# A graph layer with a gated expert mixture on one core: a shorter gate chain, the norm's shift on GpSimd, and two groups combined by TensorE alone

**Trace summary.** One profiled execution on the slowest core, in us unless ns is written; L12 is line 12 of the kernel. 1 busy time (PEld: TensorE's weight loads), 2 busy tenths in 40 slices (PEclk: granted clock), 3 DMA queues, 4 the chain that ended last, 5 costly groups with the idle time before them and its releaser, 6 DMA issues.

```text
span 1656.4 us, 19276 instructions
## 1 busy us (share of the span) xinstructions
PE 1256.0 (76%) x4676; PEld 787.4 (48%) x4676; DVE 1150.9 (69%) x3598; ACT 493.5 (30%) x975; POOL 1120.6 (68%) x1166
## 2 busy tenths in 40 slices
PE   0006975599999878777777877797299999999944
PEld 0004732255556544444444444475276666666733
DVE  7985456888899689999789999875821123223667
ACT  0003511222221434444444444332341222232232
POOL 2777777777777677777777777770177777777540
PEclk9999965699999869999979999957569999999967
DMA  6000120000000233333333333366012122222148
GB/s 161 9 2 21 57 65 2 2 2 3 2 2 3 58 102 105 103 105 106 104 104 104 105 104 104 106 92 128 15 12 73 36 48 62 76 50 48 28 85 261
DMA packets 98458, 109.85 MB, mean 66 GB/s; under 512 B 41634, under 2 KB 81724, under 8 KB 98364
## 3 DMA queue, kind: packets, MB, share of 16 engines
q0 software_dynamic: 43520, 62.08, 16.8%
q1 hardware_dynamic: 41708, 42.01, 7.8%
q10 hardware_dynamic: 13136, 4.69, 1.1%
HBM read 85.66 MB, written 23.03 MB: 66 GB/s over the span
## 4 chain that ended last, share of the span: by engine, by line
PE 57%; DVE 21%; DMA 8%; issue 5%; ACT 5%; POOL 3%; DVEq 1%; ACTq 0%; POOLq 0%
PE bank L915 11%; PE bank L969 10%; PE bank L980 10%; DMA RT<-table,POSI 7%; PE bank L887 5%; PE bank L877 5%; PE bank L896 4%; ACT RT L669 3%; POOL RT L549 2%; PE bank L855 2%; PE bank L819 2%; PE bank L817 1%; DVE RR L1339 1%; DVE RR L1075 1%; DVE RR L1338 1%
## 5 line engine op out<-in xcount | busy, mean ns | idle before, releaser
L549 POOL DMA_INDIRECT RT<-table,POSI x440 | 422.6, 960 | 142.0 <-PE bank L915 78.6
L537 POOL DMA_INDIRECT recs<-RS,POSI x392 | 389.4, 993 | 156.0 <-issue 123.7
L915 PE MATMUL bank<-RT 128*128 128x256 f32 x880 | 328.1, 466 | 105.0 <-ACT RT L669 52.9
L669 ACT ACTIVATE RT<-RR,RS 128x128 f32<-128x128 f16 x440 | 229.5, 525 | 328.3 <-PE bank L915 324.5
L563 POOL DMA_INDIRECT RR<-table,SRCSI x256 | 247.4, 966 | 81.3 <-issue 81.3
L915 PEld LDWEIGHTS bank<-RT 128*128 128x128 f32 x880 | 162.4, 217 | 232.7 <-ACT RT L669 147.7
L1338 DVE TENSOR_SCALAR RR<-iota,K,VAL 128x256 f16<-128x256 f16 x516 | 184.5, 358 | 10.3 <-PE bank L877 8.1
L1339 DVE TENSOR_SCALAR RR<-iota,K,KI 128x256 f16<-128x256 f16 x516 | 190.1, 369 | 0.0
L969 PE MATMUL bank<-XN,RQ 128*128 128x512 f32 (+1 forms) x448 | 183.1, 564 | 5.2 <-ACT RT L709 4.7
L980 PE MATMUL bank<-RQ,RT 128*128 128x256 f32 x800 | 177.7, 381 | 0.0
L980 PEld LDWEIGHTS bank<-RQ,RT 128*128 128x128 f32 x800 | 152.6, 191 | 29.7 <-issue 9.3
(11 more groups left out here) (384 smaller groups left out, 1680.7 us busy)
## 6 DMA issues: line engine op xcount, KB each, us to landing
RT<-table,POSI POOLq DMA_INDIRECT x440, 2.8
recs<-RS,POSI POOLq DMA_INDIRECT x392, 2.1
y_dram<-ring_n SPq DMA_DIRECT2D x20, 256.0 KB, 2.2
y_dram<-ring_t SPq DMA_DIRECT2D x20, 256.0 KB, 2.2
RQ<-in_L_ffn_W SPq DMA_DIRECT2D x2, 2048.0 KB, 11.7
RR<-table,SRCSI POOLq DMA_INDIRECT x256, 2.4
RQ<-y_dram SPq DMA_DIRECT2D x8, 512.0 KB, 8.9
RR<-y_dram SPq DMA_DIRECT2D x8, 512.0 KB, 10.0
```

What stands on the lines that cost most here:

```text
L537: gp.indirect_dma_start(recs, at_index(POSI, c), REC[:, c, :], None).then_inc(scattered[h], 16)
L549: gp.indirect_dma_start(ROWS[j % 16], None, table1, at_index(POSI, j)).then_inc(slot[j % 16], 16)
L669: act.activation(SW[j % 8], of_chunk[j // BUNCH % 2][:, :, j % BUNCH], ACT.Copy, scale=REC[:, j:j + 1, 2]).then_inc(sw_ready, 1)
L915: mm(B[j // 2 % 4][:, 0:D], SW[j % 8], ROWS[j % 16], start=(j % 2 == 0), stop=(j % 2 == 1)).then_inc(seg_done, 1)
```

**Old kernel.**

- median of three runs: 1659.23 us
- the profiled execution, its own time: 1658.19 us
- its span: 1656.4 us
- busy: PE, DVE, POOL, ACT: 1256.0, 1150.9, 1120.6, 493.5 us
- chain that ended last, by engine: PE 57%, DVE 21%, DMA 8%, issue 5%, ACT 5%, POOL 3%

**Reference program.**

```python
# norm over nodes
mean = jnp.mean(agg, axis=0)
var = jnp.mean(jnp.square(agg - mean), axis=0)
y = jnp.tanh((agg - mean) * jax.lax.rsqrt(var + BN_EPS) * gamma + beta)
...
# gates and experts; h, e (edge scores) from x @ W_gat
e_max = jax.ops.segment_max(e, dst, num_segments=M)
ee = jnp.exp(e - e_max[dst])
alpha = ee / (jax.ops.segment_sum(ee, dst, num_segments=M)[dst] + 1e-16)
agg = jax.ops.segment_sum(h[src] * alpha[:, :, None], dst, num_segments=M).reshape(M, 16) + b_gat
scores = _layernorm(agg, ln_gamma, ln_beta).reshape(M, HEADS, NUM_EXPERTS).mean(1)
topk_s, topk_i = jax.lax.top_k(scores, 2)
w = jax.nn.softmax(topk_s, axis=-1)
for ei in range(NUM_EXPERTS):
    g = jnp.where(topk_i == ei, w, 0.0).sum(-1)
    hh = jax.nn.gelu(x @ W1[ei] + b1[ei], approximate=False)
    out = out + g[..., None] * (hh @ W2[ei] + b2[ei])
```

**Modification.**

- Norm over nodes: VectorE only multiplies, with the factor held in a PSUM bank; GpSimd adds the shift, part by part, and ScalarE's tanh waits for GpSimd.
- Corrections: ScalarE does the exponential of the weights before the last expert's GELUs of the single tile; TensorE multiplies the corrections before the third expert's second product; VectorE copies them out before that expert's result.
- Gates: the factor 1/16 of the variance goes into the root, the mean over heads into the weights; scale and mean over heads are taken before the root's result is used; the ranks come from one comparison of all pairs, three that mend ties and one sum.
- Combination: groups 4 and 3 (second and third in the order) are summed over all four experts by TensorE, in two blocks of eight diagonals each; three pairs of banks rotate; ScalarE's blocks of diagonals are interleaved with its steps for the second half of the gates.

```diff
+WHOLE = (1, 2)
+ON_PE = ([(j, e) for j in range(4) for e in (3, 2)],)
+ALL_ON_PE = tuple([(j, e) for j in two for e in (3, 2, 1, 0)] for two in ((0, 1), (2, 3)))
+BLOCKS = tuple((i, some) for i in range(GROUPS + 1) for some in (ALL_ON_PE if i in WHOLE else ON_PE))
...
 # gpsimd, after the gathers of the first block
+            for n in range(PARTS_N):
+                ag = AG[:, PART * n:PART * n + PART, :]
+                gp.wait_ge(scaled, n + 1)
+                gp.tensor_tensor(ag, ag, rowv[:, 3, :].unsqueeze(1).to_broadcast([P, PART, D]), ALU.add).then_inc(shifted, 1)
...
 # scalar
             for n, ag, sq in parts:
-                act.wait_ge(bn_go, 3 + PARTS_N + n + 1)
+                act.wait_ge(shifted, n + 1)
                 act.activation(ag, ag, ACT.Tanh).then_inc(act_bn, 1)
...
-            hidden(GROUPS, 1)
+            for e in range(NE - 1):
+                gelus(GROUPS, e, 1)
             act.wait_ge(carry_go, 4)
             act.activation(weight, weight, ACT.Exp, scale=-1.0).then_inc(esc_done, 1)
+            gelus(GROUPS, NE - 1, 1)
...
-            for half, (low_t, high_t) in enumerate(HALVES):
+            def gate_steps(half):
...
                 act.activation(nexp[:, some, :], nexp[:, some, :], ACT.Exp).then_inc(node_done, 1)
-                root(6 + half, gstat[:, some, 1], gstat[:, some, 1])
+                root(6 + half, gstat[:, some, 1], gstat[:, some, 1], 1.0 / (GH * NE))
+                yield
                 act.wait_ge(gate_go, half + 1)
                 act.activation(rank[:, some, :], gates[:, some, :], ACT.Exp).then_inc(gate_done, 1)
-                act.wait_ge(gates_ready, half + 1)
-                for i in range(2) if half == 0 else range(2, GROUPS + 1):
-                    diagonal(i)
+                yield
+            steps = gate_steps(0)
+            next(steps)
+            next(steps)
+            act.wait_ge(gates_ready, 1)
+            for b in range(3):
+                diagonals(b)
+            steps = gate_steps(1)
+            next(steps)
+            diagonals(3)
+            next(steps)
+            diagonals(4)
+            act.wait_ge(gates_ready, 2)
+            for b in range(5, len(BLOCKS)):
+                diagonals(b)
...
 # tensor
-            second(GROUPS, 2, 1)
             pe.wait_ge(carry_go, 5)
             for h in range(GH):
                 last = mm(B[1][:, 5 * h:5 * h + 5], weight[:, h, :], small[:, 32 + 5 * h:37 + 5 * h], start=True, stop=True)
             last.then_inc(carry_done, 1)
+            second(GROUPS, 2, 1)
             second(GROUPS, 3, 1)
...
-                    o = B[2 + 2 * (i % 2) + j // 2][:, D * (j % 2):D * (j % 2) + D]
-                    last = mm(o, diag[i % 2][:, n, :], results(g, e)[:, j, :], start=(e == 3), stop=(e == 2))
+                        o = B[2 + 2 * (i % 3) + j // 2][:, D * (j % 2):D * (j % 2) + D]
+                        made = made + 1
+                        pe.wait_ge(diag_ready, made)
+                        last = mm(o, diag[b % 2][:, n, :], results(g, e)[:, j, :],
+                                  start=(e == 3), stop=(e == (0 if i in WHOLE else 2)))
...
 # vector
-            v(tt(stat[:, 1, :], stat[:, 1, :], rowv[:, 2, :], ALU.mult))
+            v(tt(B[6][:, 0:D], stat[:, 1, :], rowv[:, 2, :], ALU.mult))
             for n, ag, x1 in parts:
-                v(tt(ag, ag, wide(stat[:, 1, :]), ALU.mult))
-                tt(ag, ag, wide(rowv[:, 3, :]), ALU.add).then_inc(bn_go, 1)
+                tt(ag, ag, wide(B[6][:, 0:D]), ALU.mult).then_inc(scaled, 1)
...
 # vector, find_gates
-                v(ts(moments_of[:, :, 0], moments_of[:, :, 0], 1.0 / (GH * NE), None, ALU.mult))
-                v(tt(shares2, shares2, moments_of[:, :, 0:1].to_broadcast([P, tiles, GH * NE]), ALU.subtract))
+                v(stt(shares2, moments_of[:, :, 0:1].to_broadcast([P, tiles, GH * NE]), -1.0 / (GH * NE), shares2, ALU.mult, ALU.add))
                 v(tt(shares3, shares2, shares2, ALU.mult))
                 v(red(moments_of[:, :, 1], shares3, AX.X, ALU.add))
-                v(ts(moments_of[:, :, 1], moments_of[:, :, 1], 1.0 / (GH * NE), None, ALU.mult))
                 ve.sem_inc(stats_ready, 1)
+                v(tt(shares2, shares2, some_w(3), ALU.mult))
+                v(red(weights_of, shares2.rearrange("p t (h e) -> p t e h", e=NE), AX.X, ALU.add))
                 ve.wait_ge(root_ready, 6 + half)
...
-                for e in range(NE):
-                    me = weights_of[:, :, e:e + 1]
-                    if e:
-                        v.go(tt(shares3[:, :, 0:e], weights_of[:, :, 0:e], me.to_broadcast([P, tiles, e]), ALU.is_ge))
-                    v.go(ve.memset(shares3[:, :, e:e + 1], 0.0))
...
-                    v(red(shares3[:, :, 4 + e], shares3[:, :, 0:NE], AX.X, ALU.add))
+                v(tt(better, weights_of.unsqueeze(2).to_broadcast([P, tiles, NE, NE]),
+                     weights_of.unsqueeze(3).to_broadcast([P, tiles, NE, NE]), ALU.is_gt))
+                for e in range(1, NE):
+                    v.go(tt(better[:, :, e, 0:e], weights_of[:, :, 0:e], weights_of[:, :, e:e + 1].to_broadcast([P, tiles, e]), ALU.is_ge))
...
+                v(red(how_many, better, AX.X, ALU.add))
                 ve.wait_ge(gate_done, half + 1)
...
             from_pe(0)
-            for i in range(1, GROUPS + 1):
+            from_pe(1)
+            by_gates(3)
+            from_pe(2)
+            from_pe(3)
+            for i in range(4, GROUPS + 1):
                 by_gates(i)
                 from_pe(i)
```

More of the change, by code:

```diff
@@ L34 @@
 EM = FE // P
-ON_PE = tuple((j, e) for j in range(4) for e in (3, 2))
 GH = 4
@@ L49 @@
 HALVES = ((12, T), (0, 12))
+WHOLE = (1, 2)
+ON_PE = ([(j, e) for j in range(4) for e in (3, 2)],)
+ALL_ON_PE = tuple([(j, e) for j in two for e in (3, 2, 1, 0)] for two in ((0, 1), (2, 3)))
+BLOCKS = tuple((i, some) for i in range(GROUPS + 1) for some in (ALL_ON_PE if i in WHOLE else ON_PE))
+ENDS = tuple(max(b for b, (i, some) in enumerate(BLOCKS) if i == k) + 1 for k in range(GROUPS + 1))
 KEPT = GROUPS - 1
@@ L325, in build @@
         (consts, padded, x_in, src_padded, src_in, dst_in, weight_in, recs_filled, edges2_in, recs_zeroed, bd_zeroed, weights_in, signs,
-         vec_step, stats_ready, root_ready, cnt_ready, pre_ready, pos1_ready, wxt_ready, wxt_out, wc_ready,
+         scaled, shifted, vec_step, stats_ready, root_ready, cnt_ready, pre_ready, pos1_ready, wxt_ready, wxt_out, wc_ready,
          wc_out, hh_ready, xr_ready, tp_done, t_out, proj_done, proj_out, sup_ready, mlp_in, ag_zeroed,
@@ L335, in build @@
                 "consts padded x_in src_padded src_in dst_in weight_in recs_filled edges2_in recs_zeroed bd_zeroed weights_in signs "
-                "vec_step stats_ready root_ready cnt_ready pre_ready pos1_ready wxt_ready wxt_out wc_ready "
+                "scaled shifted vec_step stats_ready root_ready cnt_ready pre_ready pos1_ready wxt_ready wxt_out wc_ready "
                 "wc_out hh_ready xr_ready tp_done t_out proj_done proj_out sup_ready mlp_in ag_zeroed "
@@ L438, in _ @@
             sp.dma_start(EW2, A["L0_ffn_W2"].rearrange("e (k p) n -> p e k n", p=P)).then_inc(experts_in, 16)
-            sp.wait_ge(bn_go, 3 + 2 * PARTS_N)
+            sp.wait_ge(shifted, PARTS_N)
             for e in range(NE):
@@ L588, in _, with root @@
                 act.dma_start(dst, src, allow_slow_non_contiguous=True).then_inc(weights_in, 16)
-            def root(k, tile, var):
+            def root(k, tile, var, scale=1.0):
                 act.wait_ge(stats_ready, k)
-                act.activation(tile, var, ACT.Sqrt, bias=epsc[:, 0:1], scale=1.0).then_inc(root_ready, 1)
+                act.activation(tile, var, ACT.Sqrt, bias=epsc[:, 0:1], scale=scale).then_inc(root_ready, 1)
             act.wait_ge(consts, N_CONSTS)
@@ L740, in _, with diagonals @@
             act.activation(nexp, nexp, ACT.Exp).then_inc(node_done, 1)
-            def diagonal(i):
+            def diagonals(b):
+                i, some = BLOCKS[b]
                 g = ORDER[i]
-                if i >= 2:
-                    act.wait_ge(gb_done, i - 1)
-                for n, (j, e) in enumerate(ON_PE):
+                if b >= 2:
+                    act.wait_ge(gb_done, b - 1)
+                for n, (j, e) in enumerate(some):
                     if 4 * g + j < T:
-                        act.activation(diag[i % 2][:, n, :], ident[:, :], ACT.Copy,
+                        act.activation(diag[b % 2][:, n, :], ident[:, :], ACT.Copy,
                                        scale=gates[:, 4 * g + j, e:e + 1]).then_inc(diag_ready, 1)
-            for half, (low_t, high_t) in enumerate(HALVES):
+            def gate_steps(half):
+                low_t, high_t = HALVES[half]
                 some = slice(low_t, high_t)
@@ L1009, in _ @@
             last.then_inc(carry_done, 1)
+            second(GROUPS, 2, 1)
             second(GROUPS, 3, 1)
[L1014 to L1017, removed]
```

(56 more changed lines are left out.)

**Outcome.** The kernel now needs 0.79% less time.

The changed kernel takes 1644.78 us (median of four runs, 1642.97 to 1645.17) beside 1657.53 us for the kernel before on the same chip: 12.75 us less. The ratio of the runs is 0.9921, with a 95% interval of 0.9909 to 0.9933. On another chip the same kernel gave 0.9925 (0.9908 to 0.9941).

What follows compares the result with a forecast made beforehand. The prediction took the chain that ended last to be shortened in the norm and the tail: 5.5 + (2.6 + 6.8, about 9.5) = 15 us, 1659.2 - 15 = 1644 us. Range: 1638 to 1650 us in 8 cases of 10.

Steps and rivals of the forecast that it cites:

- The norm: Norm over nodes: moving five shifts from VectorE to GpSimd lets the first-half root start earlier, taken as 5.5 us.
- The corrections: Start of the tail: VectorE's 4.04 us wait for the exponential shrinks, TensorE's projection still ahead; 2.2 us.
- The gate chain: Gates in the tail: some ten small instructions fewer and the root hidden, about 3.1 us a half.
- the gates as a whole: Tail, corrections included: gates ready near 1620.5 instead of 1623.1, 2.6 us, part lost to an exponential queued on ScalarE.
- Two groups off VectorE: Tail after the gates: VectorE drops two groups of products, 2 x 3.4 us, counted as 6.8 us.
- the sum: Whole kernel: 5.5 us from the norm plus 9.5 us from the tail, 15 us off 1659.2, giving 1644.
- TensorE's added blocks: Tail: the blocks for the two groups moved to TensorE fit under the gates' second half; no time counted.

**Why the prediction was right, and which terms were off.**

I forecast 1644 us, 15 us less than before, and measured 1644.78 us, 12.75 us less (ratio 0.9921, 0.9909 to 0.9933). The main cause is the tail, from the first gate instruction to the last sum: VectorE had run there without a wait of over 0.5 us, and with shorter gates and two groups of products less the tail fell from 59.67 to 53.58 us. The norm gave 3.5 us and the reordered corrections 2.2. The other 2.1 us of the 13.9 us between the profiles go with a higher TensorE clock ahead of the corrections, which no step had forecast.

- **The norm, forecast at 5.5 us, gave 3.5.** This is the term that was mis-sized. I priced a shift on GpSimd at 2.8 us from a copy, feared more, and took a value between. The shifts take 2.9 us alone, but 4.1 us each while VectorE adds two SBUF tensors, whose sums stretch from 1.48 to 2.40 us. With these sums held back all five shifts took 2.9 us. VectorE's multiplies, with the factor in PSUM, stayed at 1.48 us beside them. With the shifts back on VectorE the norm took 43.15 us instead of 39.46, the tail was unchanged, and the ratio rose from 0.9921 to 0.9950 (0.9934 to 0.9967), so this gain is real and not given back. The Trainium skill's SBUF — State Buffer, Who interferes with whom, states that a VectorE instruction with two SBUF inputs contends with a GpSimd instruction that reads SBUF, and one with at most one does not; the trace agrees, and here both sides lengthen.
- **The corrections, forecast at 2.2 us, gave 2.2** between the two traces: the weights' sum on VectorE starts 9.7 us earlier in the span, and the gates start 2.2 us sooner after VectorE's first step behind TensorE's broadcast. No run undid this part alone.
- **The gate chain, forecast at 3.1 us a half, gave 3.17 in the first half**, and in the second I forecast that part of it is lost because an exponential is queued on ScalarE behind a block of diagonals. That step held, but one wait was missed: the second half waits twice, 3.90 and 3.65 us, and became 3.8 us longer than before. With the corrections, the forecast was 2.6 us for the gates as a whole; it came to 1.6.
- **Two groups off VectorE, forecast at 6.8 us, shortened the stretch after the gates by 6.75 us**, as the sum had it. But the terms do not add up as separate gains. With the two groups shared again by VectorE and TensorE the tail was only 1.9 us longer than the changed kernel's; with the long gate chain again, only 2.3. Each edit covers for the other.
- **What I did not see is the chain behind them.** I counted only VectorE, ScalarE and TensorE's blocks, and had TensorE's added blocks fit under the gates' second half. They did not: the last ended at 1621.1, 5.3 us after the gates, and only VectorE's products of another group hid that, but for 0.5 us. The results that lie in DRAM are loaded once the gathers are done; group 4 lands 8.4 us after its first load is issued (1596.97 to 1605.35), the DMA engines run full at 348 GB/s, about 6 us a group, and TensorE needs another 19.2 us for 80 matmuls. That chain now ends last, by a little, and the loads' slack at the end fell from 6.4 to 0.5 us. Putting ScalarE's exponentials first made the second half of the gates 6.7 us earlier and the kernel no faster (1643.04 beside 1643.25 us): VectorE then waited 8.9 us for TensorE and a load. With the two groups shared again, TensorE stood still for 3.8 us until a load landed. Issuing one group's load earlier, with no compute instruction changed, shortened the tail by 3.1 us.

So the mechanism was right in the main, and the closeness of 1644 to 1644.78 us is luck. The forecast was 2 us too high for the norm and 1 us for the gates; 2.1 us of clock that nobody had counted made up for most of that in the profile; and the kernel before, run again, took 1657.53 us and not the 1659.23 that the sum started from. The waits for ScalarE, the obvious thing to mend in the new profile, cost nothing there by themselves.

**What to carry to other kernels.**

When two edits shorten the same engine's path, price the next chain as well: each edit alone may buy nearly all that both buy together, and a wait that stands out in the new profile may be slack of that chain. To tell, take the wait away and see where the idle time goes. Work moved to GpSimd should not run beside VectorE instructions that read two SBUF tensors; here a factor in PSUM kept five multiplies clear of it, and three sums that were not kept clear stretched five shifts from 14.3 to 18.0 us.

**What the runs showed of the hardware.**

- A GpSimd add of 1,280 elements a partition takes 2.89 us, and 4.12 us beside VectorE's sum of two SBUF tensors, which goes from 1.48 to 2.40 us: both lose, by 1.23 and 0.92 us where 1.39 and 1.05 us of the other were still to run. ScalarE's tanh on the same tile changed neither.
- Loads of 512 KB from DRAM, queued one behind the other, moved 348 to 351 GB/s for 18 us on end, with the DMA share at its top. That set the pace of a stage that looked bound by compute: TensorE's block for a group started 0.1 us after the group's last load landed (1623.53 and 1623.62).
- 16 matmuls of 128x256 took 3.69 us at a granted clock of 1.00 (2.4 GHz) and 6.41 us after TensorE had stood still for 3.8 us, where the granted clock began at 0.50 (1.2 GHz).
